# Gated scan and binary feed-forward on one core: tokens of a group dealt to partitions as 4p+j instead of 128j+p

## What was changed

Partition p holds tokens 4p, 4p+1, 4p+2 and 4p+3 of a group, where it held p, 128+p, 256+p and 384+p. The four rows of a partition are then one run of 2 KB in DRAM, on the way in and on the way out, where they were four runs of 512 B. Each transpose of a tile writes every fourth column of the PSUM tile, and `project_out` loads every fourth column of `gated`; between the two, the columns are in the order of time as before. A half of the first group is now two columns out of every four.

```diff
-    HALF = JH * P
+    def in_time(columns):
+        return columns.rearrange("d (p j) -> d j p", j=J)
     def of_half(hT, half):
-        return hT[:, half * HALF:(half + 1) * HALF]
+        return hT.rearrange("d (p j) -> d p j", j=J)[:, :, half * JH:(half + 1) * JH]
...
-        gated = sb("gated", [P, 2, C, J, P])
+        gated = sb("gated", [P, 2, C, GT])
...
-        turn_first = [turn[:, 0:JH * P], rows[ROW_BANKS - 1][:, 0:JH].rearrange("p j d -> p (j d)")]
+        turn_first = [turn[:], rows[ROW_BANKS - 1][:].rearrange("p j d -> p (j d)")]
...
-        x_dram = x.rearrange("(g j p) d -> g p j d", p=P, j=J)
-        out_dram = out.rearrange("(g j p) d -> g p j d", p=P, j=J)
+        x_dram = x.rearrange("(g p j) d -> g p j d", p=P, j=J)
+        out_dram = out.rearrange("(g p j) d -> g p j d", p=P, j=J)
...
-                nc.scalar.activation(of_half(hT_hi[:, 0], half), turn_first[half], ACT.Copy, ...)
+                nc.scalar.activation(of_half(hT_hi[:, 0], half), of_half(turn_first[half], half), ACT.Copy, ...)
...
-                    last = nc.tensor.transpose(turn[:, j * P:(j + 1) * P], xs[:, g % 2, j], ident[:])
+                    last = nc.tensor.transpose(in_time(turn[:])[:, j], xs[:, g % 2, j], ident[:])
...
-                    last = nc.tensor.transpose(turn_first[half][:, i * P:(i + 1) * P], xs[:, 0, j], ident[:])
+                    last = nc.tensor.transpose(in_time(turn_first[half])[:, j], xs[:, 0, j], ident[:])
...
-                        last = nc.tensor.matmul(rows[n % ROW_BANKS][:, j], gated[:, g % 2, k, j], wout_sb[:, k],
+                        last = nc.tensor.matmul(rows[n % ROW_BANKS][:, j], in_time(gated[:, g % 2, k])[:, j], wout_sb[:, k],
...
-                nc.vector.scalar_tensor_tensor(out=of_half(hT_lo[:, 0], half), in0=turn_first[half], ...)
+                nc.vector.scalar_tensor_tensor(out=of_half(hT_lo[:, 0], half), in0=of_half(turn_first[half], half), ...)
...
-                nc.vector.tensor_tensor(gated[:, g % 2].rearrange("d c j p -> d c (j p)"), s[:, g % 2], z[:, g],
+                nc.vector.tensor_tensor(gated[:, g % 2], s[:, g % 2], z[:, g],
                                         ALU.mult).then_inc(gated_ready, 1)
```

More of the change, by code:

```diff
@@ L364, in norm_weight_first @@
                 act.wait_ge([xT_first_ready, xT_ready][half], 1)
-                nc.scalar.activation(of_half(hT_hi[:, 0], half), turn_first[half], ACT.Copy, scale=wnorm_sb[:, 0:1]).then_inc([hThi_first_ready, hThi_ready][half], 1)
+                nc.scalar.activation(of_half(hT_hi[:, 0], half), of_half(turn_first[half], half), ACT.Copy, scale=wnorm_sb[:, 0:1]).then_inc([hThi_first_ready, hThi_ready][half], 1)
             def take(key, dst, func, **more):
@@ L758, in norm_weight_low_first @@
                 dve.wait_ge([hThi_first_ready, hThi_ready][half], 1)
-                nc.vector.scalar_tensor_tensor(out=of_half(hT_lo[:, 0], half), in0=turn_first[half],
+                nc.vector.scalar_tensor_tensor(out=of_half(hT_lo[:, 0], half), in0=of_half(turn_first[half], half),
                                                scalar=wnorm_sb[:, 0:1], in1=of_half(hT_hi[:, 0].bitcast(F32), half),
```

## What the kernel has to compute

```python
h = x * rsqrt(mean(x * x, -1) + 1e-5) * w_norm
u, z = split(h @ W_in.T)              # 256 channels each
u = silu(u)
lam = sigmoid(u @ W_dt.T + b_dt)
s[t] = lam[t] * s[t-1] + (1 - lam[t]) * u[t]     # along the 256 tokens of a sequence
y = (s * silu(z)) @ W_out.T
x1 = layernorm(x + (x + y))
bw1, bw2 = (mean(abs(w), 1) * sign(w) for w in (w1, w2))
out = layernorm(x1 + gelu(x1 @ bw1.T + b1) @ bw2.T + b2)
```

## Where the time went without the edit

| | before |
|---|---|
| time, median of two runs | 74.29 us |
| the profiled execution's own time | 74.7 us |
| its span in the profile | 72.9 us |
| TensorE (PE) busy | 62.1 us, 85% |
| VectorE (DVE) busy | 57.0 us, 78% |
| ScalarE (ACT) busy | 50.9 us, 70% |
| GpSimd (POOL) busy | 23.8 us, 33% |
| chain that ended last: PE, DVE, POOL, ACT, DMA | 39%, 21%, 9%, 8%, 7% |
| mean granted TensorE clock | 0.987 |

### Its profile

The page is one execution under the profiler, slowest core; times in us unless marked ns, Lnnn a source line. Parts: engine busy times, 40 slices in busy tenths (PEclk is TensorE's granted clock), DMA queues, the critical chain, the costliest instruction groups (busy, mean ns, idle before and its releaser), DMA issues.

```text
span 72.9 us, 1208 instructions
## 1 busy us (share of the span) xinstructions
PE 62.1 (85%) x370; PEld 51.2 (70%) x370; DVE 57.0 (78%) x170; ACT 50.9 (70%) x99; POOL 23.8 (33%) x46
## 2 busy tenths in 40 slices
PE   1999878999999999994999999955999999999000
PEld 1976654568448988982886889935989998998000
DVE  0448778999999999997399999994893469687950
ACT  6135759999979989659999999455599437973100
POOL 4080694000000004941700004844407001867530
PEclk9999999999999999999999999999999999999995
DMA  0879995000000000000000000000000310006322
GB/s 2 211 218 296 329 325 166 4 0 0 0 4 0 9 0 0 0 0 4 0 0 0 0 0 9 0 0 0 0 0 0 108 36 0 9 0 192 101 72 72
DMA packets 6886, 3.95 MB, mean 54 GB/s; under 512 B 736, under 2 KB 6496, under 8 KB 6880
## 3 DMA queue, kind: packets, MB, share of 16 engines
q1 hardware_dynamic: 6880, 3.87, 18.1%
HBM read 2.82 MB, written 1.05 MB: 53 GB/s over the span
## 4 chain that ended last, share of the span: by engine, by line
PE 39%; DVE 21%; POOL 9%; ACT 8%; DMA 7%; issue 5%; SPq 5%; POOLq 1%; DVEq 0%
PE rows L648 12%; PE wide L600 10%; DMA bdt_sb<-in_b_dt 7%; DVE s L808 5%; DVE stats L823 4%; POOL rstd L296 4%; ACT x L413 3%; PE wide L638 3%; PE wide L636 3%; PE rows L614 2%; POOL minus_m L301 2%; PE wide L557 2%; PE wide L551 2%; PE wide L552 2%; DVE s L799 2%
## 5 line engine op out<-in xcount | busy, mean ns | idle before, releaser
L648 PEld LDWEIGHTS rows<-bw2T,hid 128*128 128x128 f32 x128 | 14.9, 192 | 0.3
L648 PE MATMUL rows<-bw2T,hid 128*128 128x128 f32 x128 | 15.0, 275 | 0.0
L301 POOL TENSOR_SCALAR minus_m<-mv 128x4 f32<-128x4 f32 (+1 forms) x6 | 2.6, 441 | 35.1 <-DVE mv L826 35.1
L370 ACT ACTIVATE hid<-wide,b_sb,alpha 128x512 f32<-128x512 f32 x16 | 11.6, 777 | 2.8 <-PE wide L638 2.8
L808 DVE TENSOR_TENSOR_SCAN s<-lam,s 128x256 f32<-128x256 f32 x16 | 10.1, 673 | 0.0
L296 POOL TENSOR_TENSOR rstd<-vare,minus_half 128x4 f32<-128x4 f32 (+1 forms) x9 | 8.9, 984 | 0.7
L551 PE MATMUL wide<-hT_hi,win_lo 128*128 128x512 f32 (+1 forms) x20 | 7.9, 406 | 0.1
L600 PE MATMUL wide<-u,wdt_sb 128*128 128x512 f32 x16 | 7.4, 597 | 0.6 <-ACT u L370 0.6
L614 PEld LDWEIGHTS rows<-wout_sb,gated 128*128 128x128 f32 x64 | 7.6, 192 | 0.4 <-DVE gated L817 0.2
L614 PE MATMUL rows<-wout_sb,gated 128*128 128x128 f32 x64 | 7.8, 276 | 0.0
L823 DVE BATCH_NORM_STATS2 stats<-v 128x6 f32<-128x128 f32 x32 | 7.3, 282 | 0.4
(11 more groups left out here) (76 smaller groups left out, 121.8 us busy)
## 6 DMA issues: line engine op xcount, KB each, us to landing
x_sb<-in_x SPq DMA_DIRECT2D x3, 256.0 KB, 4.3
w_sb<-in_w SPq DMA_DIRECT2D x2, 256.0 KB, 5.5
out_y<-y SPq DMA_DIRECT2D x2, 256.0 KB, 2.3
out_y<-y SPq DMA_DIRECT2D x4, 128.0 KB, 1.8
x_sb<-in_x SPq DMA_DIRECT2D x2, 128.0 KB, 2.2
win_sb<-in_W_inT SPq DMA_DIRECT2D x1, 256.0 KB, 2.9
wdt_sb<-in_W_dtT SPq DMA_DIRECT2D x1, 256.0 KB, 5.0
w2T_sb<-in_w2T SPq DMA_DIRECT2D x1, 256.0 KB, 5.2
```

What stands on the lines that cost most here:

```text
L370: nc.scalar.activation(dst, wide[i % BANKS][:], func, **more).then_inc(chunk_taken, 1)
L648: last = nc.tensor.matmul(rows[n % ROW_BANKS][:, j - a], hid[:, g % 2, c, j * P:(j + 1) * P], bw2T[:, c], start=(c == 0), stop=(c == HC - 1))
```

## Measured

Slower: a run takes 9.6% more time than it did.

The changed kernel took 81.48 us (median of 11 runs, 81.08 to 81.88), beside 74.43 us for the kernel before in the same rounds (median of 10): a ratio of 1.0957, 95% interval 1.0921 to 1.0993. It is slower by 7.05 us.

The account below looks back on a forecast made before the run. The prediction took loads to bound the kernel up to about 11 us, then mostly TensorE and VectorE in fixed order. Its sum: 74.3 - 0.8 (loads) - 0.1 (store) + 0.1 (PSUM writes) = 73.5 us, range 72.4 to 75.4.

Parts of the forecast that it names:

- The step that failed: In the projection out, loads of every fourth column were expected to stay hidden behind the products, at no cost.
- The rival with the slower load: Unhidden load taking twice as long: each projection out up to 1.8 us more, about 77 us; slower by over 2%: 0.24.
- The gain from the loads: At the start, longer runs of x land the bias sooner and remove TensorE's idle 0.64 us: 0.8 us less in all.
- The store's 0.1 us: At the end, the last store, 1.8 us to landing, may give 0.1 us.
- The strided PSUM writes: Writes to PSUM with a stride were expected to cost about 0.1 us on the chain.

## Review

### Why the prediction was wrong

The forecast was 73.5 us, a little faster; the kernel took 81.48 us. The main cause is one operand: `project_out` loads every fourth column of `gated` as its stationary operand, 16 bytes from one float32 to the next. That edit alone, in the kernel before, took 81.41 us; the changed kernel with only that edit taken back took 74.87 us.

**The step that failed: "I expect the strided loads to stay hidden".** The prediction had the load of every fourth column run behind the products at no cost. A pair of load and product took about 0.11 us before, with the load overlapped. With the stride, and nothing else changed in the pair, the pairs follow each other at half that rate: 16 of them in 3.61 us of the chain of waits, 0.226 us each.

```profile
24.27 3.61 PE rows L617 x16
```

The prediction gave no measured reason why the load should have that much room. The load's own row showed 192 ns and now shows 328, 0.14 us more, and a pair takes 0.11 us more: the load is no longer hidden.

**The rival with the slower load named the cause, and its time was too low.** The prediction named it as the strongest way to a slower kernel. It put 77 us on a doubled load, because it counted only the last of the four projections as wholly on the path. The start times say what each was worth (us from the start of the span; the last column is VectorE's last group of instructions):

| kernel | first gate product | the four projections out | last VectorE work |
|---|---|---|---|
| before | 11.14 | 23.85, 29.80, 40.52, 50.46 | 68.94 |
| changed | 11.47 | 24.11, 31.89, 43.17, 55.05 | 76.11 |
| changed, neighbouring columns loaded | 11.51 | 24.15, 30.10, 40.81, 50.75 | 69.22 |
| before, with the new order in DRAM only | 10.04 | 22.68, 28.63, 39.35, 49.29 | 67.76 |

From one start to the next the changed kernel loses 1.83, 0.56, 1.94 and, after the last projection, 2.58 us. Three of the four are paid in full, though before the change the chain between 24 and 50 us ran through VectorE, ScalarE and GpSimd. VectorE's fixed order has the residual (the instruction that adds the projection's rows to x) wait for those rows: it had never waited for them, and now waits 6.1 us in all. Only behind the second projection was there slack, 1.3 us of the 1.83; the rest of each delay went straight into the chain of waits, which now runs through all four projections.

The rest of the last stretch is TensorE's clock. In the profiled execution of the changed kernel it fell during the last projection, which TensorE had begun right after a wait of 1.52 us and four transposes: the granted clock was 0.79 on average from 55 to 58 us and 0.50, that is 1.2 GHz, from 57 to 60 us. The wait alone does not decide it: the kernel before waited 1.55 us at the same place and its clock stayed at 1.00. What does is not shown. The transposes with these waits, changed kernel and kernel before:

```profile
54.56 0.66 PE L630 MATMUL turn<-ident,x 128*128 128x128 f32 x4 [1.52 <-ACT x L416]
```

```profile
49.97 0.66 PE L627 MATMUL turn<-ident,x 128*128 128x128 f32 x4 [1.55 <-ACT x L413]
```

The chain of waits there (start us, us, what) shows two of the products behind it at 0.43 us each, where they take 0.23 at full clock; the busy times by stretch show the clock.

```profile
55.22 3.84 PE rows L617 x16
59.05 0.43 PE wide L639
59.48 0.43 PE wide L641
...
60.30 0.23 PE wide L641
```

```profile
55.00:58.00 3.00, 3.00 (x15) 3.00 (x14) 1.30 (x2) 1.27 (x2) 1.42 (x3) 0.79 0.00 0
...
57.00:58.00 1.00, 1.00 (x6) 1.00 (x6) 0.19 (x1) 0.00 (x0) 0.00 (x0) 0.50 0.00 0
58.00:60.00 2.00, 2.00 (x8) 1.81 (x8) 0.88 (x2) 0.00 (x0) 0.00 (x0) 0.50 0.00 0
```

(Its columns: stretch, its length, busy us of PE, PEld, DVE, ACT and POOL, granted clock, share of the DMA engines, GB/s.) It is a side effect worth about half a microsecond: the executions of the changed kernel with a mean granted clock of 0.99 or more had spans of 79.2 to 79.9 us, 79.4 in the middle, against 79.9 us in the profiled one. Most of the loss is there without it.

**The gain from the loads was forecast at 0.8 us and is there when the new order in DRAM is alone.** With that order alone the kernel took 73.68 us, 0.7 us less than before; the bias was used at 8.54 us instead of 9.86 (in the four kernels with the old order it was 9.54 to 9.86, in the four with the new one 8.54 to 8.90), the first gate product started 1.1 us sooner, and every later start kept that lead. (The profiled executions, at 74.7 and 73.48 us, lie further apart than the medians do.) The store's 0.1 us is there as well: a 128 KB store took 1.7 us to land, not 1.8, and from the start of VectorE's last work to the end of the span it is 3.7 us, not 4.0.

**A step that was not in the prediction took that gain back.** The first group's halves became pairs of columns, so 16 products read two float32 out of every four as their moving operand. They then follow each other every 0.23 us instead of 0.12. The first gate product starts at 11.51 us instead of 10.04, and the time goes from 73.68 to 74.87 us. With these pairs alone, in the old order in DRAM, it starts at 11.52 us and the kernel takes 75.03 us, 0.6 us more than before: the longer products now cover the wait for the bias. So together with the pairs the new order in DRAM is worth about 0.2 us, which is within the noise of these runs, and not the 0.8 of the forecast. The prediction looked at loads and PSUM writes, and not at the moving operands.

**The strided PSUM writes cost nothing**, where 0.1 us was allowed: four transposes took 0.60 us before and after.

Taken one after the other, the steps from the kernel before to the changed one are -0.7 us for the order in DRAM, +1.2 us for the paired columns with the PSUM writes, and +6.6 us for the strided load. As differences between one kernel and the next they add up to the measured 7.05 by themselves, but for rounding.

### What to carry to other kernels

When a change moves a reordering from one place to another, price every operand that gets a stride, by role: what TensorE loads, what it streams, what it writes, what VectorE writes; here the four cost 6.6, 0.6 to 1.2, 0 and (when it was tried instead) 2.7 us. If TensorE must load a strided float32 operand, a step of 8 bytes was nearly free here and one of 16 was not; do not count on a hidden load staying hidden. A slower instruction that is repeated in every stage should be counted in full at each of them unless a row shows the wait that would absorb it.

### What the runs showed of the hardware

One figure fits the three strided reads of TensorE that were run: about 1.8 ns for each 16 bytes of a partition that are touched, which is an estimate from these times. A load of every fourth column touches 128 such pieces, and its pairs of load and product took 226 ns (1.77 ns a piece). A product on one half of the first group, 256 columns as two out of every four, also touches 128, and took 0.23 us where neighbouring columns took 0.12. A load of every second column touches 64, which at that rate is 113 ns, just the 0.11 us that a pair takes anyway, and it cost 0.4%. In each case the touched pieces fill one unbroken stretch, 2 KB in the first two and 1 KB in the third. So the runs do not tell whether the pieces or the length of the stretch set the pace, and that it is the memory at all is inferred from these rows. The Trainium skill, page "SBUF — State Buffer", section "Specifications (TRN2)", has lines of 16 bytes and asks for at least two hits in each for full bandwidth. For the loads the trace agrees (196 ns with two hits, 329 with one); for the float32r products (float32r is the type in which TensorE takes those operands) it does not, since two hits in each line still doubled them, and there the measurement decides. The same row of the page adds a penalty for each cross to a new line, and the doubled products do cross twice as many lines.

The strided load does not follow TensorE's clock. The last projection of the changed kernel took 4.00 us though half of it ran at a granted clock of 0.5, and the one before, at full clock, 3.94 us. None of its 64 loads took over 332 ns, and half took 329 or less. Products on neighbouring columns went from 0.23 to 0.43 us at that clock, and their loads from 0.19 to 0.33 us:

```profile
L617 PEld LDWEIGHTS rows<-wout_sb,gated x64: 308/329/332, 23.9 to 58.4; 128*128 128x128 f32 x64
```

```profile
58.85 0.33 PEld L641 LDWEIGHTS wide<-x1T_lo,sign 128*128 128x128 f32 x1
...
60.13 0.19 PEld L639 LDWEIGHTS wide<-x1T_hi,sign 128*128 128x128 f32 x1
```

Writing every fourth column of PSUM did not slow the transposes: duration ns min/median/max, before and after.

```profile
L528 PE MATMUL turn<-ident,xs x12: 271/273/273, 9.7 to 16.8; 128*128 128x128 f32 x12
```

```profile
L531 PE MATMUL turn<-ident,xs x12: 272/272/273, 10.8 to 17.1; 128*128 128x128 f32 x12
```

The Trainium skill, page "PSUM — Partial Sum Buffer", section "Specifications (TRN2)", says that any access to PSUM that isn't contiguous slows matmuls significantly; for these float32 transposes the trace does not agree.

VectorE's gate took 1.97 us instead of 1.22 when its output of 1,024 float32 was scattered 512 bytes apart, with both inputs read in order.
